# Last softmax between taps, the squares summed inside the even finish, and a new order of the last variances

### What does this kernel compute?

```python
def _layernorm_c(x, w, b):                      # over the 192 channels of each pixel
    mu = jnp.mean(x, axis=1, keepdims=True)
    var = jnp.mean(jnp.square(x - mu), axis=1, keepdims=True)
    return (x - mu) / jnp.sqrt(var + EPS_LN) * w[None, :, None, None] + b[None, :, None, None]
...
x_norm = _layernorm_c(x, ln1_w, ln1_b)          # x here is _gn(x)
q = _dwconv3x3(_conv1x1(x_norm, wq), dwq)       # 192 -> 192 channels, then 3x3 per channel
k = _dwconv3x3(_conv1x1(x_norm, wk), dwk)
v = _dwconv3x3(_conv1x1(x_norm, wv), dwv)
...                                             # 8 heads of 24 channels, L = 4096 pixels
q = q / jnp.maximum(jnp.linalg.norm(q, axis=-1, keepdims=True), EPS_NORM)
k = k / jnp.maximum(jnp.linalg.norm(k, axis=-1, keepdims=True), EPS_NORM)
attn = jax.nn.softmax(jnp.einsum('bndl,bnel->bnde', q, k) * scale[None], axis=-1)
out = jnp.einsum('bnde,bnel->bndl', attn, v).reshape(B, C, H, W)
...
x = x + _layernorm_c(out, ln2_w, ln2_b)
```

### What was edited?

In five even steps (4 to 12) the sum of squares of chunk `d+3` is added between the scaling and the residual addition of the finish, instead of at the start of the next odd step. The last two stages of the group norm on VectorE follow each other without a pair of taps between them. The first three stages of the last softmax stand between the last taps. Chunk 11 is finished before the squares of chunks 12 and 13 are added, and their third part is no longer added on VectorE: the matmul takes both parts.

```diff
                 else:
-                    if ln:
+                    if ln and not (d % 2 == 1 and d > 4):
                         sum_squares(d + 2)
...
                 for n in range(1, ROUNDS + 1):
-                    if gn and n in (2, 4):
-                        group_norm((d + 3) // 4, 3 + n // 2)
-                    if d == CH - 1 and n == ROUNDS:
-                        softmax(B - 1, 0)
+                    if gn and n in (1, 2):
+                        group_norm((d + 3) // 4, 3 + n)
+                    if d == CH - 1 and n in (5, 6, 7):
+                        softmax(B - 1, n - 5)
                     if n > 1 or soft:
                         tap_pair(d, n)
                 if d % 2 == 0 and in_range(d + 3):
                     center(d + 3)
-                if 0 <= d - 4 < CH - 6:
+                if d % 2 == 0 and 0 <= d - 4 < CH - 6:
+                    scale_output(d - 4)
+                    if in_range(d + 3):
+                        sum_squares(d + 3)
+                    add_residual(d - 4)
+                elif 0 <= d - 4 < CH - 6:
                     finish(d - 4)
...
-            for stage in range(1, 6):
+            for stage in range(3, 6):
                 softmax(B - 1, stage)
             add_squares(CH - 6, 1)
             for stage in range(6, 8):
                 softmax(B - 1, stage)
             finish(CH - 6)
+            finish(CH - 5)
             add_squares(LATE_OUT, 1)
-            scale_output(CH - 5)
-            add_squares(LATE_OUT, 2)
-            add_residual(CH - 5)
             finish(CH - 4)
...
-                pe.wait_ge(o_done, out_n(CH - 6, 2))
+                q = c - c % 2
+                pe.wait_ge(o_done, out_n(q, 2))
                 cols = slice(HN * (c % 2), HN * (c % 2) + HN)
-                nc.tensor.matmul(stat[:, :], mean_bd[:, :], square_of(CH - 6, 0)[:, cols], start=True, stop=False)
-                nc.tensor.matmul(stat[:, :], mean_bd[:, :], square_of(CH - 6, 2)[:, cols], start=False, stop=True).then_inc(ovar_done, 1)
+                nc.tensor.matmul(stat[:, :], mean_bd[:, :], square_of(q, 0)[:, cols], start=True, stop=False)
+                nc.tensor.matmul(stat[:, :], mean_bd[:, :], square_of(q, 2)[:, cols], start=False, stop=True).then_inc(ovar_done, 1)
...
-                        if c in (CH - 6, CH - 5):
+                        if c < CH - 2:
                             sum_in_two_parts(tok)
                             continue
-                        pe.wait_ge(osum_done, c // 2 + (c < CH - 6) + (c == CH - 1))
+                        pe.wait_ge(osum_done, c - CH // 2)
```

### Where does the old version spend its time?

The page is one execution under the profiler, slowest core; times in us unless marked ns, Lnnn a source line. Parts: engine busy times, 40 slices in busy tenths (PEclk is TensorE's granted clock), DMA queues, the critical chain, the costliest instruction groups (busy, mean ns, idle before and its releaser), DMA issues.

```text
span 621.7 us, 14173 instructions
## 1 busy us (share of the span) xinstructions
PE 542.4 (87%) x5664; PEld 279.1 (45%) x5664; DVE 487.7 (78%) x543; ACT 436.0 (70%) x956; POOL 99.5 (16%) x94
## 2 busy tenths in 40 slices
PE   2889898899989989998888989998888989896882
PEld 1643455455544445354444355354454455562220
DVE  2694398888978879779978879679968489796586
ACT  1436595787775977888945988888945988882571
POOL 3000020201200503040510503040500500000000
PEclk9669899999998989999989989999979999997995
DMA  9538499679947689679939385568719465874266
GB/s 200 87 68 208 106 205 202 136 166 212 201 112 166 131 220 186 149 193 230 224 59 252 85 203 161 140 190 202 191 37 250 91 166 165 225 189 103 51 145 159
DMA packets 86440, 100.53 MB, mean 162 GB/s; under 512 B 13604, under 2 KB 63336, under 8 KB 86376
## 3 DMA queue, kind: packets, MB, share of 16 engines
q1 hardware_dynamic: 85680, 99.19, 68.9%
q10 hardware_dynamic: 696, 0.45, 0.4%
HBM read 35.11 MB, written 12.58 MB: 77 GB/s over the span
## 4 chain that ended last, share of the span: by engine, by line
PE 38%; DVE 33%; ACT 12%; issue 5%; POOL 4%; DMA 3%; SPq 2%; ACTq 0%; DVEq 0%
PE slot L1241 11%; DVE vt L895 11%; DVE vs L895 6%; PE slot L1305 5%; PE stat L1195 3%; PE gs L1285 3%; PE slot L1257 3%; POOL gsum L503 3%; PE slot L1309 3%; PE slot L1235 3%; PE slot L1273 2%; ACT Yq L639 2%; DVE z L887 2%; DVE xr L950 2%; DVE z L882 2%
## 5 line engine op out<-in xcount | busy, mean ns | idle before, releaser
L1241 PE MATMUL slot<-z,wT 64*128 64x512 f32 x768 | 181.2, 611 | 6.6 <-ACT Yq L639 3.3
L895 DVE SCALAR_TENSOR_TENSOR vt<-Yv,dw_v,vt 128x1024 f32<-128x1024 f32 x120 | 172.1, 1434 | 1.9
L1241 PEld LDWEIGHTS slot<-z,wT 64*128 64x128 f32 x768 | 72.0, 190 | 91.8 <-issue 85.9
L1257 PE MATMUL slot<-P,wdw 64*32 64x256 f32 x3072 | 98.0, 390 | 0.5 <-DMA P<-Yq 0.2
L895 DVE SCALAR_TENSOR_TENSOR vs<-Yv,dw_v,vs 128x1024 f32<-128x1024 f32 x56 | 78.7, 1406 | 5.9 <-ACT Yv L668 5.9
L503 POOL TENSOR_TENSOR gsum<-z 128x512 f32<-128x512 f32 x13 | 35.9, 2761 | 274.9 <-ACT z L558 274.9
L1257 PEld LDWEIGHTS slot<-P,wdw 64*32 64x32 f32 x3072 | 57.5, 108 | 40.1 <-issue 23.9
L679 ACT ACTIVATE acc<-acc 128x256 f32<-128x256 f32 x168 | 67.9, 424 | 0.0
L639 ACT ACTIVATE Yq<-slot,bias 128x512 f32<-128x512 f32 x96 | 60.6, 690 | 0.0
L724 ACT ACTIVATE acc<-slot 128x1024 f32<-128x1024 f32 x48 | 48.9, 1019 | 16.6 <-PE slot L1257 16.3
L1273 PE MATMUL slot<-ident,acc 128*128 128x128 f32 x384 | 52.4, 279 | 2.5 <-ACT acc L724 2.4
(11 more groups left out here) (194 smaller groups left out, 655.6 us busy)
## 6 DMA issues: line engine op xcount, KB each, us to landing
P<-Yq SPq DMA_DIRECT2D x384, 132.0 KB, 3.8
z<-in_x_dram SPq DMA_DIRECT2D x30, 384.0 KB, 5.8
xr<-in_x_dram SPq DMA_DIRECT2D x26, 384.0 KB, 7.0
xs<-in_x_dram SPq DMA_DIRECT2D x24, 384.0 KB, 5.7
out_dram<-xr SPq DMA_DIRECT2D x24, 384.0 KB, 5.8
qkT<-in_x_dram SPq DMA_DIRECT2D x4, 384.0 KB, 6.5
out_dram<-qkT SPq DMA_DIRECT2D x4, 384.0 KB, 4.2
xr<-in_x_dram SPq DMA_DIRECT2D x6, 128.0 KB, 10.9
```

What stands on the lines that cost most here:

```text
L895: nc.vector.scalar_tensor_tensor(out=o, in0=src, scalar=wcol, in1=o, op0=ALU.mult, op1=ALU.add).then_inc(done if n == ROUNDS else step, 1)
L1241: last = nc.tensor.matmul(dst[:, HN * j:HN * j + HN], wT[half(j), g, 128 * t:128 * t + 128], zb[half(j), g, :], start=(g == 0), stop=(g == ...
L1257: last = nc.tensor.matmul(dst[32 * k:32 * k + 32, at:at + PX], wdw[half(h), NG * t + g, dd, :], P3[half(h), t, g, :].rearrange("p (a e) -> ...
```

### How long did it take before?

| | |
|---|---|
| median of 3 runs | 622.95 us (622.7 to 623.39) |
| the profiled execution's own time | 623.5 us |
| its span in the profile | 621.7 us |
| granted PE clock, mean | 0.945 of full |
| busy: PE, VectorE (DVE), ScalarE (ACT), GpSimd (POOL) | 87%, 78%, 70%, 16% |
| chain that ended last: PE, DVE, ACT, issue, POOL | 38%, 33%, 12%, 5%, 4% |
| VectorE idle for ScalarE's factor before `normalise` (L887) | 20.9 us in 8 waits |
| VectorE idle for ScalarE's squares before `sum_squares` (L865) | 18.7 us in 10 waits |
| ScalarE idle for VectorE's centring before `square` (L564) | 31.1 us in 10 waits |
| PE idle for the sum of squares before L1206 | 11.5 us in 5 waits |

### What was predicted before the run?

No engine alone limits the steady steps: VectorE runs without a gap into the centring in odd steps, PE and ScalarE lead in even ones. Terms -2 -2 +4 -3.8 +0.8 = -3.0 us give 620.0 us, range 616.0 to 623.6.

### Did it help?

The kernel now needs 0.52% less time.

The changed kernel takes 620.35 us (median of 5 runs, 619.53 to 620.7) against 623.39 us (5 runs, 622.7 to 624.13): a ratio of 0.9948, 95% interval 0.9927 to 0.9969. That is 3.2 us faster, with 1.9 to 4.6 us as its bounds. The three runs of before that were known ahead had a median of 622.95 us. The profiled execution's span fell from 621.7 to 618.7 us.

The account below looks back on a forecast made before the run.

Parts of the forecast that it names:

- the steady steps: Odd steps, squares ahead of the residual addition: PE gains up to 3.5 us each, about 0.5 us kept at four: -2 us.
- the step before the last taps: Before the last taps, where VectorE waited 2.55 us for an evacuation: 2 us counted as gained.
- the group norm: Stage 5 right behind stage 4: VectorE stands about 1.9 us in each of three steps; 4 us lost likely, 5 at most.
- the end: Last softmax, first three stages between taps: fourth stage starts about 568.5 us, 3.8 us earlier, and PE's outputs follow.
- the variances from two parts: Two late variances: one more matmul pair each, 1.02 us; first hidden behind ScalarE, second costing about 0.8 us.
- Finishing chunk 11 first: Near the end, chunk 11's finish moved first: claimed to fill idle time of VectorE, with no size given.

### Why was the prediction right in the sum and wrong in its parts?

The main cause of the 3.2 us is that VectorE now does two small pieces of work ahead of longer ones for which nobody waits.

- The first three stages of the last softmax stand between the last taps. PE had stood 5.58 us for the sum of the norms, and the stretch from chunk 15's first tap to the scaling of chunk 12 fell from 48.03 to 46.22 us. With this move alone, on the kernel before, the ratio was 0.9940 (0.9917 to 0.9962).
- The sums of squares of the odd steps stand ahead of the residual addition. With only them put back the ratio was 0.9972 (0.9952 to 0.9991) instead of 0.9948 (0.9927 to 0.9969), intervals that overlap; the trace is clearer. PE's 11.5 us in five waits for them came back as 13.5 us, and so did what hangs on them: GpSimd's addition for the mean took 9.55 and 7.92 us before, 1.74 and 1.53 us after the change, and 8.30 and 7.92 us with the squares put back. PE waited 8.7 us for it before, not at all after, and 8.0 us with the squares put back; and VectorE, which waited 1.32 and 2.66 us for PE in the softmaxes behind, waits there no longer.

How the 3.2 us divide between the two is not settled by the times, whose intervals are about 0.2% to either side. By the changed kernel's profile it is 1.64 us up to the last taps, 1.81 us in the softmax, and 0.54 us given back in the tail, 2.91 us in all. The first of these is the least certain: three more kernels with the same program up to the last taps reached them 1.4 to 3.7 us sooner. The forecast was 620.0 us (616.0 to 623.6), the measured median 620.35 us. Its terms were -2 us for the steady steps, -2 us for the step before the last taps, +4 us for the group norm, -3.8 us for the end and +0.8 us for the variances from two parts.

- **The group norm, +4 us: wrong.** It was the largest error. The forecast had the last stage of the group norm right behind the fourth, with VectorE standing still for GpSimd's power between them. I took 1.52 us for GpSimd's power from the row of before, added hand-overs, and counted 1.9 us for each of three steps. But that duration was taken while a tap ran on VectorE. With no tap behind the fourth stage (L854) the power takes 0.55 us and VectorE stands 0.66 us:

```profile
373.49 0.55 POOL L487 TENSOR_TENSOR gn_a<-gm,mhalf 128x1 f32<-128x1 f32 x1 [18.30 <-DVE gm L854]
```

  The Trainium skill (page "SBUF — State Buffer", section "SBUF: two separate sides") says that a VectorE operation with two inputs in SBUF and a GpSimd operation that reads SBUF hold a shared pair of ports for a whole instruction, and the other one waits. The traces agree in size: before, the power took 1.52 us where it started 0.16 us into a tap of 1.27 us, and 0.55 us where no tap ran: 0.97 us more, with 1.11 us of the tap left. I also counted nothing for the bias coming 3.8 to 4.9 us earlier. In step 1 it repaid 1.8 us, so the three steps together cost nothing (+0.8 us in each of the other two), and with this last stage alone put back the ratio was 0.9937 (0.9912 to 0.9961) against 0.9948, no difference within the intervals.
- **The steady steps, -2 us, and the step before the last taps, -2 us: right in sign, too high for this profile, and by another path.** The whole stretch up to chunk 15's first tap, the group norm with it, came out 1.64 us ahead. The forecast let PE gain up to 3.5 us in each odd step. 1.5 us of that were a slow group of 64 depthwise matmuls, 3.42 us instead of 1.96 us, which stood behind only one of the five waits (2.58 us behind another, 1.96 us behind the other three); with the squares put back the same wait of 2.41 us was followed by 1.96 us. I had missed that in a group-norm step PE cannot write the variance before VectorE has read the group means from the same tile: there it still waited 2.22 us, with the sum of squares ready. And I had put nothing for GpSimd. The forecast said that in even steps PE leads, but in the softmaxes of steps 8 and 12 VectorE stood 1.32 and 2.66 us for PE, which was late from its waits for GpSimd's sum. These waits went, and there the stretch of VectorE shrank by 3.5 us, of which 1.5 us were left at the next first split taps. VectorE's wait for the evacuation before chunk 14's taps fell from 2.55 to 1.51 us, half of what I counted.
- **The end, -3.8 us: the start of the fourth stage right, what follows from it wrong.** The fourth stage of the softmax came 4.05 us earlier by the softmax itself. That PE's outputs would follow it is the step that failed: in the changed kernel the variance of chunk 10 took 3.75 us with a granted clock of 0.50, the 1.2 GHz level, and before 1.96 us at 1.00, the 2.4 GHz level. With the softmax's early stages put back behind the taps it was 1.96 us at 1.00 again. The first eight matmuls of the output behind it took 2.38 us instead of 1.94 us too. So 1.81 us of the 4.05 us are left.
- **The variances from two parts, +0.8 us: right in size at its place.** The second scaling of the pair now waits 0.88 us, and the lead over before falls from 3.45 to 2.59 us. Then 0.31 us come back at the next variance, whose PE wait was 1.08 us and whose matmuls took 1.12 us, where before it was 1.93 us and 2.07 us. Finishing chunk 11 first brought nothing: VectorE's wait after it is 6.53 us, since chunk 12 is paced by PE and ScalarE.

So three parts of the sum were off by 2 to 4 us, in opposite directions, and cancelled: that the sum came within 0.4 us of the measured median is luck.

### What carries over to other kernels?

When an engine in program order holds up another, look for small pieces that others wait for behind long ones that nobody waits for, and check every resource that the waiting engine needs: here a sum of squares was ready 2.2 us early and PE still stood, since its output tile had not been read. Then follow the earlier start past the engine that waited: here much of what it brought came from an addition on GpSimd that no longer took 7.9 to 9.6 us, and from the engines that had waited for it. A duration read from a trace holds for what ran beside it; before a hand-over is priced, ask whether the neighbour will still run. And a stretch on PE that is moved earlier may lie at another clock: here that took back 2.2 of 4.05 us.

### What did the runs show of the hardware that was not expected?

- An addition of 128x512 on GpSimd, beside VectorE's taps that follow each other without a gap, mostly took 1.3 to 2.4 us, but seven times in the eight profiles 7.6 to 9.6 us: twice in each of the three kernels with the squares in their old place, and once with the last group-norm stage put back. During the one of 7.92 us (442.12 to 450.04 us before) VectorE started taps of 1.28 us every 1.20 us until 447.65 us. In the changed kernel, where it took 1.53 us, the tap that started 0.33 us after it took 2.29 us. GpSimd's spans are rough, but its second addition and PE's waits of 8.0 to 8.7 us for it follow the long ones. Why it is held in one place among the taps and not in another is open.
- PE's clock was down at chunk 10's variance in all six kernels with the early stages of the last softmax, and in neither with the late ones. With them, the first pair of matmuls of chunk 10's variance took 1.37 to 2.08 us and the second 1.74 to 1.92 us; with the late stages 1.10 and 1.02 us. In the late form the low clock came earlier, right behind the idle time of 5.6 us (3.68 us for eight matmuls instead of 1.94 us), where PE went on to wait for VectorE anyway. The Trainium skill (page "TensorE: Matmul & The Clock Gate", section "What's actually happening") says that the clock has two levels and is set by how busy PE has been lately; the levels agree with the granted clocks of 0.50 and 1.00. Filling most of the longest wait, 2.22 us, did not keep the clock up, and what would is open.
- The same code met different clocks in different executions. In the softmax of step 4 the granted clock from 188 to 192 us was 0.57 in the changed kernel and 0.86 in the one with the variances put back, and 64 depthwise matmuls took 3.66 and 2.82 us. At VectorE's next first split tap (209.39 us before) the first of them was 0.01 us ahead of before and the second 1.31 us. At chunk 15's first tap four kernels with the same program up to there stood at 544.70, 546.86, 546.96 and 548.36 us, so the steady steps could be read only from several profiles: these four average 546.7 us, and the two with the program of before up to there (549.02 and 550.00 us) 549.5 us.
